# A two-layer gated transformer kernel: routing gates moved to GpSimd, norms split over two engines, the order of the work redrawn

### What is the reference?

```python
x = x + tanh(g_xattn[0]) * L0_xattn(ln(x), ctx)   # slot attention, 3 iterations, GRU update
x = x + tanh(g_ffn[0])   * L0_ffn(ln(x))          # 8 linear experts 128x128, top 2
x = x + tanh(g_xattn[1]) * L1_xattn(ln(x), ctx)   # attention, 256 keys
x = x + tanh(g_ffn[1])   * L1_ffn(ln(x))          # 8 experts 128->512->128, gelu, top 2
# L0_ffn:  top_val, top_idx = top_k(x @ gate_w.T, 2); w = softmax(top_val)
#          out = sum over the two of w * (x @ We[top_idx])
```

### What was edited?

First layer's routing: `max_index` stays on VectorE; the masks and gates go to GpSimd, in another form. VectorE's expert sums use two accumulators. Each norm's odd tile goes to VectorE, its even tile stays on ScalarE. The GRU state weights get their own semaphore and are transposed ahead of the input weights. The last expert's output is gated, transposed, added and stored in two halves. All four engines' lists are ordered anew.

```diff
+            # GpSimd
+            def route_masks(s):
+                pool.wait_ge(dve_done[s], DVE_AT["ix"])
+                pool.wait_ge(half_tg_ready, 2)
+                pool.tensor_copy(ixf[:, tiles(s), :], ix[:, tiles(s), :]).then_inc(pool_done[s], 1)
+                pool.wait_ge(pool_done[s], POOL_AT["ixf"])
+                for q, n in ((q1, 0), (q2, 1)):
+                    for t in range(MT * s, MT * s + MT):
+                        last = pool.tensor_scalar(q[:, t, :], iota8[:, :], ixf[:, t, n:n + 1], half_tg[:, 2:3], ALU.is_equal, ALU.mult)
+                    last.then_inc(pool_done[s], 1)
+                pool.wait_ge(pool_done[s], POOL_AT["q2"])
+                pool.tensor_tensor(gw1[:, tiles(s), :], q2[:, tiles(s), :], q1[:, tiles(s), :], ALU.subtract).then_inc(pool_done[s], 1)
+                pool.tensor_tensor(gw0[:, tiles(s), :], q1[:, tiles(s), :], q2[:, tiles(s), :], ALU.add).then_inc(pool_done[s], 1)
+            def route_gates(s):
+                pool.wait_ge(act_done[s], ACT_AT["tanh"])
+                pool.wait_ge(pool_done[s], POOL_AT["qd"])
+                pool.tensor_tensor(gw1[:, tiles(s), :], gw1[:, tiles(s), :], over(td[:, tiles(s)], NE), ALU.mult).then_inc(pool_done[s], 1)
+                pool.wait_ge(pool_done[s], POOL_AT["qt"])
+                pool.tensor_tensor(gw0[:, tiles(s), :], gw0[:, tiles(s), :], gw1[:, tiles(s), :], ALU.add).then_inc(pool_done[s], 1)
...
             # GpSimd's list, its part around the first routing
-            split_down(3); we0_high(); slot_rstd(3, 2); split_up(4); norm_rstd(0, 1); we0_low(); norm_rstd(1, 1)
-            gate_low(); split_down(4); split_up(5); split_down(5); sum_experts(0, 0); slot_rstd(2, 3)
+            split_down(3); split_up(4); slot_rstd(3, 2); gate_low(); split_down(4); split_up(5); half_gate()
+            we0_low(); norm_rstd(0, 1); norm_rstd(1, 1); route_masks(0); route_gates(0); sum_experts(0, 0)
+            route_masks(1); route_gates(1); sum_experts(0, 1); slot_rstd(2, 3); sum_experts(1, 0); norm_rstd(0, 2)
...
             # ScalarE
             def normalise(s, k):
-                act.wait_ge(dve_done[s], DVE_AT["norm", k])
-                for t in range(MT * s, MT * s + MT):
-                    last = act.activation(xn_tok[:, t, :], x_tok[:, t, :], ACT.Identity, scale=rs[:, k, t:t + 1],
-                                          bias=nmr[:, k, t:t + 1])
-                last.then_inc(act_done[s], 1)
+                t = MT * s
+                act.wait_ge(dve_done[s], DVE_AT["offset", k])
+                act.activation(xn_tok[:, t, :], x_tok[:, t, :], ACT.Identity, scale=rs[:, k, t:t + 1],
+                               bias=nmr[:, k, t:t + 1]).then_inc(act_done[s], 1)
...
             # VectorE
+            def normalise_odd(s, k):
+                t = MT * s + 1
+                dve.wait_ge(pool_done[s], POOL_AT["rstd", k])
+                dve.scalar_tensor_tensor(xn_tok[:, t, :], x_tok[:, t, :], mv[:, k, t, 0:1],
+                                         rs[:, k, t:t + 1].to_broadcast([P, D]), ALU.subtract, ALU.mult).then_inc(dve_done[s], 1)
-            def route_masks(s): ...
-            def route_gates(s): ...
             def add_experts(s, j):
...
-                for e in range(GE):
-                    if e > 0:
-                        dve.wait_ge(dve_done[s], DVE_AT["expert", j, e - 1])
-                    dve.scalar_tensor_tensor(x_tok[:, t, :], SC(s)[:, e * D:(e + 1) * D], gw0[:, t, e:e + 1], x_tok[:, t, :],
-                                             ALU.mult, ALU.add).then_inc(dve_done[s], 1)
+                dve.scalar_tensor_tensor(x_tok[:, t, :], y[0], w[0], x_tok[:, t, :], ALU.mult, ALU.add).then_inc(dve_done[s], 1)
+                dve.tensor_scalar(odd_acc[:, t, :], y[1], w[1], None, ALU.mult).then_inc(dve_done[s], 1)
+                dve.wait_ge(dve_done[s], DVE_AT["expert", j, 0])
+                dve.scalar_tensor_tensor(x_tok[:, t, :], y[2], w[2], x_tok[:, t, :], ALU.mult, ALU.add).then_inc(dve_done[s], 1)
+                dve.wait_ge(dve_done[s], DVE_AT["expert", j, 1])
+                dve.scalar_tensor_tensor(odd_acc[:, t, :], y[3], w[3], odd_acc[:, t, :], ALU.mult, ALU.add).then_inc(dve_done[s], 1)
             def finish_experts(s):
...
+                dve.tensor_tensor(x_tok[:, tiles(s), :], x_tok[:, tiles(s), :], odd_acc[:, tiles(s), :], ALU.add).then_inc(dve_done[s], 1)
...
-            gate_output(15); add_sum(1); store_sum(1)
+            add_sum(1); last_output(0); last_output(1); store_sum(0, 1); store_sum(1, 1)
...
             # TensorE
-            def gru_transposes():
-                pe.wait_ge(ld_gru, 32)
-                ...
-            vec_a_(); slot_query_keys(); context_columns(0); first_columns(1); first_columns(0); gru_transposes()
-            slot_keys(0); hidden(0, 1); rstd_rows(0, 1); hidden(1, 1); rstd_rows(1, 1); value_gates(); vectors()
+            context_columns(0); vec_a_(); slot_query_keys(); state_transposes(); input_transposes(); slot_keys(0)
+            first_columns(1); first_columns(0); value_gates(); hidden(1, 1); hidden(0, 1); rstd_rows(1, 1)
...
-            down(62); down(63); sum_tokens(1); last_tokens(1)
+            sum_tokens(1); down(62); down(63); last_tokens(0, 1); last_tokens(1, 1)
```

More of the change, by code:

```diff
@@ L214, in flamingo_gated_two_layer_kernel @@
             "vecA_ps", "vecA_ready", "mq_ps", "mq_ready", "bias_ready", "dve_step"))
-        wT_ps, wT_ready, gxw_ps, gxw_ready = (sem(n) for n in ("wT_ps", "wT_ready", "gxw_ps", "gxw_ready"))
+        wihT_ps, wihT_ready, whhT_ps, whhT_ready, gxw_ps, gxw_ready = (sem(n) for n in (
+            "wihT_ps", "wihT_ready", "whhT_ps", "whhT_ready", "gxw_ps", "gxw_ready"))
         ctxT_ps, ctxT_ready, kq_ps, kq_ready = (sem(n) for n in ("ctxT_ps", "ctxT_ready", "kq_ps", "kq_ready"))
@@ L263, in flamingo_gated_two_layer_kernel @@
                             "slots"),
[L264 to L268, removed]
+            "x1", ("st", 1), ("mv", 1), ("ve", 1), "vo", ("offset", 1), ("norm", 1), ("low", 1),
+            "lg", "m8", "dl", "ix",
+            *[("expert", j, e) for j in range(MT) for e in range(GE)], "x2_odd", "x2",
+            ("st", 2), ("mv", 2), ("ve", 2), ("offset", 2), ("norm", 2), "attn_max", "attn_inv", "x3",
+            ("st", 3), ("mv", 3), ("ve", 3), ("offset", 3), ("norm", 3), ("low", 3))
         POOL_AT = numbered(
-            *each_iteration("rst"), ("rstd", 1), ("pair", 0), ("sum", 0), ("pair", 1), ("sum", 1),
+            *each_iteration("rst"), ("rstd", 1), "ixf", "q1", "q2", "qd", "qs", "qt", "gw", ("pair", 0), ("sum", 0), ("pair", 1), ("sum", 1),
             ("rstd", 2), ("rstd", 3))
@@ L373, in _ @@
                 load_gates(k)
-            store_half(1)
-            sp.wait_ge(stored, 32)
+            for c in range(2):
+                t2 = slice(HT + MT * c, HT + MT * c + MT)
+                sp.wait_ge(o_ready, 2 + c)
+                sp.dma_start(out_v[:, t2, :], o_tok[:, t2, :]).then_inc(stored, 16)
+            sp.wait_ge(stored, 48)
         @block.gpsimd
@@ L658, in _ @@
[L658 to L672, removed]
@@ L683, in _ @@
-            normalise(2, 3); gelu(28); norm_high(2, 3)
-            for n in range(29, 32):
+            context_columns(0); context_squares(0); input_weights(); state_weights(); first_slots(1); first_slots(0)
+            slot_keys(0); value_gates(); hidden(1, 1); rstd_rows(1, 1); vectors(); hidden(0, 1); context_columns(1)
+            rstd_rows(0, 1); context_squares(1); exps(1, 1); attn_weights(); exps(0, 1); slot_keys(1); first_slots(2)
+            update_columns(1, 1); attn_key_weights(); update_columns(0, 1); reset_gate(1, 1); hidden(2, 1)
@@ new lines, in _ @@
+            reset_gate(0, 1); first_slots(3); update_gate(1, 1); rstd_rows(2, 1); gates(); update_gate(0, 1)
+            candidate(0, 1); hidden(3, 1); candidate(1, 1); squares(0, 2); rstd_rows(3, 1); squares(1, 2)
+            hidden(0, 2); exps(2, 1); exps(3, 1); hidden(1, 2); rstd_rows(0, 2); exps(0, 2); rstd_rows(1, 2)
+            update_columns(2, 1); exps(1, 2); reset_gate(2, 1); gate_high(); update_columns(0, 2)
+            update_columns(3, 1); reset_gate(0, 2); update_gate(2, 1); update_columns(1, 2); update_gate(0, 2)
@@ new lines, in _ @@
+            candidate(0, 2); candidate(2, 1); reset_gate(3, 1); reset_gate(1, 2); squares(0, 3); update_gate(1, 2)
+            squares(2, 2); hidden(0, 3); candidate(1, 2); rstd_rows(0, 3); update_gate(3, 1); squares(1, 3)
+            hidden(2, 2); candidate(3, 1); exps(0, 3); hidden(1, 3); rstd_rows(2, 2); rstd_rows(1, 3); exps(2, 2)
+            exps(1, 3); squares(3, 2); update_columns(0, 3); reset_gate(0, 3); hidden(3, 2); update_gate(0, 3)
+            candidate(0, 3); update_columns(1, 3); rstd_rows(3, 2); update_columns(2, 2); reset_gate(1, 3); exps(3, 2)
@@ new lines, in _ @@
+            folded_values(); update_gate(1, 3); candidate(1, 3); attn_keys(0); normalise(0, 1); norm_high(0, 1)
```

(159 more changed lines are left out.)

203 lines of the change are left out of this document (85 added, 118 removed).

### Where does the old version spend its time?

How to read it: one execution, slowest core, us unless ns; L and a number is a source line. 1 busy time by engine, 2 the same in 40 slices (tenths; PEclk the granted TensorE clock), 3 DMA queues, 4 the chain that set the end, 5 groups by cost and what they waited for, 6 DMA issues and landing times.

```text
span 226.1 us, 3471 instructions
## 1 busy us (share of the span) xinstructions
PE 202.4 (90%) x1025; PEld 161.0 (71%) x1025; DVE 175.8 (78%) x550; ACT 167.0 (74%) x391; POOL 94.0 (42%) x112
## 2 busy tenths in 40 slices
PE   0998999999978676998899998997999899999993
PEld 0686889888857455875688876765877788888861
DVE  2648687787899999799899999954879667676663
ACT  3495884697456366677987797799997698999970
POOL 3535669935546646112102346695142003222220
PEclk9999999999999999999999999999999999999998
DMA  4696420321100400000001601200000131071001
GB/s 130 183 198 187 116 74 0 88 56 46 48 0 3 139 0 3 0 3 0 0 0 45 193 1 46 94 3 0 0 0 4 35 107 46 0 183 53 0 0 46
DMA packets 15336, 12.05 MB, mean 53 GB/s; under 512 B 1678, under 2 KB 12230, under 8 KB 15318
## 3 DMA queue, kind: packets, MB, share of 16 engines
q1 hardware_dynamic: 15318, 11.84, 19.2%
HBM read 11.28 MB, written 0.56 MB: 52 GB/s over the span
## 4 chain that ended last, share of the span: by engine, by line
PE 56%; DVE 24%; ACT 11%; issue 6%; DMA 1%; POOL 0%; ACTq 0%; DVEq 0%; POOLq 0%
PE PS L1332 13%; PE PS L1068 5%; PE PS L1069 5%; PE PS L1070 5%; PE PS L1186 4%; DVE hl L967 4%; DVE x_tok L910 4%; PE PS L1063 3%; PE PS L1161 3%; ACT hh L649 2%; PE PS L1146 2%; ACT c_tok L652 2%; PE PS L1198 2%; PE PS L1199 2%; PE PS L1283 2%
## 5 line engine op out<-in xcount | busy, mean ns | idle before, releaser
L967 DVE TENSOR_TENSOR hl<-c_tok,hh 128x512 fp32r<-128x512 f32 x64 | 47.6, 746 | 17.4 <-ACT c_tok L652 16.9
L649 ACT ACTIVATE hh<-PS,vec 128x512 fp32r<-128x512 f32 x64 | 44.1, 690 | 10.6 <-PE PS L1070 6.4
L652 ACT ACTIVATE c_tok<-PS,vec 128x512 f32<-128x512 f32 x64 | 43.9, 686 | 0.7 <-DVE hl L967 0.7
L478 POOL TENSOR_TENSOR late<-late 128x512 f32<-128x512 f32 x12 | 19.7, 1641 | 42.1 <-DVE late L980 41.9
L1332 PE MATMUL PS<-hh,w2h 128*128 128x512 f32 x64 | 27.4, 429 | 2.6 <-DVE hl L967 2.4
L1068 PE MATMUL PS<-xh,w1h 128*128 128x512 f32 x64 | 26.0, 406 | 1.7 <-ACT c_tok L652 1.0
L1069 PE MATMUL PS<-xl,w1h 128*128 128x512 f32 x64 | 25.3, 396 | 0.0
L1332 PE MATMUL PS<-hh,w2l 128*128 128x512 f32 x64 | 25.3, 395 | 0.0
L1070 PE MATMUL PS<-xh,w1l 128*128 128x512 f32 x64 | 25.2, 394 | 0.0
L1332 PE MATMUL PS<-hl,w2h 128*128 128x512 f32 x64 | 25.1, 392 | 0.0
L460 POOL TENSOR_TENSOR rs<-ve,neg_half 128x2 f32<-128x2 f32 x12 | 9.5, 792 | 36.5 <-DVE ve L838 36.5
(11 more groups left out here) (225 smaller groups left out, 498.9 us busy)
## 6 DMA issues: line engine op xcount, KB each, us to landing
wbc<-gates_dram SPq DMA_DIRECT2D x16, 256.0 KB, 3.5
w1r<-in_L_ffn_W SPq DMA_DIRECT2D x8, 256.0 KB, 2.6
w2r<-in_L_ffn_W SPq DMA_DIRECT2D x8, 256.0 KB, 2.8
x_tok<-in_x SPq DMA_DIRECT2D x2, 256.0 KB, 3.4
c_tok<-in_ctx SPq DMA_DIRECT2D x2, 256.0 KB, 3.7
late<-in_L_xattn_Wo SPq DMA_DIRECT2D x1, 512.0 KB, 6.4
wbc<-in_L_ffn_We SPq DMA_DIRECT2D x1, 512.0 KB, 6.5
out_x<-pn_tok SPq DMA_DIRECT2D x2, 256.0 KB, 2.4
```

What stands on the lines that cost most here:

```text
L478: pool.tensor_tensor(acc[:, half_cols(h)], acc[:, half_cols(h)], yg[k % 2], ALU.add).then_inc(y1_added, 1)
L649: act.activation(hh[n % NH][:, :], up_bank(n), ACT.Gelu, bias=b)
L652: act.activation(hx[n % 2], up_bank(n), ACT.Gelu, bias=b).then_inc(gelu_ready, 1)
L967: dve.tensor_tensor(hl[n % NH][:, :], hx[n % 2], hh[n % NH][:, :].bitcast(f32), ALU.subtract).then_inc(hl_ready, 1)
```

### How fast was the old version?

| what | value |
|---|---|
| median of 3 runs | 228.39 us (228.3 to 228.4) |
| the profiled execution's own time | 227.86 us |
| span of the profile | 226.1 us |
| granted TensorE clock, mean | 0.995 of full |
| TensorE matmul (PE) busy | 202.4 us, 90% |
| VectorE (DVE) busy | 175.8 us, 78% |
| ScalarE (ACT) busy | 167.0 us, 74% |
| GpSimd (POOL) busy | 94.0 us, 42% |
| from 20 to 60 us: PE, DVE, ACT, POOL busy | 39.96, 31.66, 27.87, 28.30 of 40 us |
| from 60 to 80 us: PE, DVE, ACT, POOL busy | 15.56, 18.97, 10.36, 11.19 of 20 us |
| from 80 to 110 us: PE, DVE, ACT, POOL busy | 24.60, 26.39, 21.64, 8.19 of 30 us |
| from 110 to 210 us: PE, DVE, ACT, POOL busy | 96.95, 79.09, 86.78, 34.89 of 100 us |

### Did it help?

Run time went down by 2.7%.

The changed kernel takes 221.99 us (221.86 to 222.40) beside 228.34 us for the kernel before: ratio 0.9728, 95% interval 0.9711 to 0.9745, or 6.2 us less. The profiled execution took 221.86 us, its span is 220.0 us.

The account below looks back on a forecast made before the run. TensorE was taken to bound 20 to 60 us and from 110 us on, VectorE's routing and expert sums 60 to 80 us. 228.4 - 2.2 - 0.9 - 0.5 - 0.6 = 224.2 us, range 221.0 to 228.2.

Parts of the forecast that it names:

- the start: At the kernel's start, the state weights' copy, coming earlier by about one copy, lets the first hidden product begin earlier: 0.5 us.
- the middle: Between 60 us and 110 us: moved gates, 2.2 us net, and norms split over two engines, 0.9 us.
- That VectorE bounds the stretch: From 60 to 80 us VectorE is busy 18.97 of 20 us; the chain of waits runs through its routing and expert sums.
- That little is to gain from 110 us on: From 110 us on TensorE is busy nearly without a gap, so changes on other engines gain little there.
- The gates: Routing of both sequences: 4.1 us leave VectorE, which takes over some 1.5 us of other work; 2.2 us net gain.
- The norms: Two tiles took ScalarE 0.78 us in a row, side by side half; two or three norms on the path: 0.9 us.
- The expert sums: Routing stretch: one further VectorE addition per sequence, counted with the norms' odd tiles as some 1.5 us; no gain of their own.
- The tail: At the end, gating in halves overlaps the transposes and the addition of the sum leaves the tail: 0.6 us.
- The way to slower: GpSimd halves the tanh gate late, delaying the first sequence's slot addition and all behind by up to 4 us: near 230.0 us.

### Why was the prediction right, and where its terms were not?

The forecast was 224.2 us with a range of 221.0 to 228.2 us; 221.99 us lies in it. 4.2 us of gain were forecast, 6.2 us measured. The kernel became faster in the stretch where it was said to, but the reasons were only in part the right ones, and that the sum came as near is in part luck: the start gave nothing that can be seen, and the middle, put at 3.1 us, gave 5.5 us.

**The main cause.** Between 60 us and the first gelu the change takes 5.8 us of busy time from VectorE (44.60 to 38.82 us) without giving it back as waiting (idle 3.9 us before, 4.8 us after); that is 4.8 us of the 6.1 us of the span. By an estimate further down some 4.5 of the 5.8 us were stalls beside GpSimd's work. It takes the moves and the new order together. With the new order and tail but the three moves undone the kernel took 228.54 us (ratio 1.0014, 0.9986 to 1.0042): no gain. With the three moves put into the old order it took 231.07 us (ratio 1.0112, 1.0055 to 1.0168): a loss, of which some 2.2 us come from two weight splits that this run moved on GpSimd to where VectorE works beside them; but up to the first gelu, ahead of these splits, it gained nothing either (108.86 us, 108.45 us before, 103.64 us in the changed kernel). Each alone cut VectorE's busy time in the stretch, to 40.8 and 41.9 us, and each gave it back as idle time, 7.9 and 7.0 us. On the chain of waits other engines took VectorE's place: with the order alone ScalarE, 10.1 us of the stretch (4.8 us before), 4.0 us of them pairs of norm tiles; with the moves alone GpSimd, 9.0 us (none before). With both, ScalarE has 3.5 us and GpSimd 2.6 us. Each of these chains is read from one execution.

**That VectorE bounds the stretch: right for the kernel before, but its load alone does not set the time.** Before, VectorE had 24.0 of the 48.5 us of the chain there. The two kernels with 3.8 and 2.75 us less of its busy time were no faster up to the first gelu. In the changed kernel TensorE is the busier one (39.84 against 38.82 of 43.64 us) and has 18.2 us of the chain, VectorE 16.7 us.

**That little is to gain from 110 us on: not so.** There sequences 2 and 3 take the same way between the gelus of units 0 and 32. The changed kernel needs 63.5 us from the one gelu to the other, 0.7 us less than before; with the gates alone put back it needs 65.0 us, with the norms alone 64.4 us, with all three moves undone 66.8 us. So the moves are worth something there too, as far as single traces show it, and the new order without them would have lost.

**The gates, 2.2 us net: the same number, but not the same thing.** With the gates alone back on VectorE the changed kernel took 224.19 us, 2.2 us more. The prediction's 2.2 us were what is left of 4.1 us of gates when 1.5 us that VectorE takes over for norms and sums are taken off, and another 0.4 us that it gives no name. Of the 4.1 us some 1.8 us were stalls and not work: in the kernel with the gates alone put back, where no GpSimd operation stands beside them, they took VectorE 1.4 and 0.9 us. And what it takes over is nearer 2.5 us in the changed kernel's trace (six odd tiles 0.26 us apart, two additions of 0.45 to 0.5 us). So the agreement is luck. The prediction also let GpSimd's latency go with one sentence, that VectorE has other work meanwhile. That is true of the new list, where seven operations fill 2.4 us of GpSimd's 2.9 us, and false of the old one, where VectorE waited 1.65 and 1.54 us for the gates. The step that failed is that each move was priced as if it kept its price in any order.

**The norms, 0.9 us: somewhat low.** With both tiles back on ScalarE alone the kernel took 223.63 us, 1.5 us more by the ratios. The prediction counted two or three pairs of tiles on the path. In the trace of before one pair stands on the chain up to the first gelu; in the new order without the split it is four. ScalarE also has a share in the gelu stretch, where such a pair of tiles took it 0.87 us between two gelus.

**The expert sums: left out of the sum.** Four sums took 1.51 us in a dependent row, and start 0.26 us apart in two interleaved ones. With the row put back alone the kernel took 222.43 us; the 0.4 us are not resolved. All three moves undone at once cost 6.5 us, one at a time 4.1 us: the rest shows only in combination.

**Stalls that the prediction counted as work.** In the trace of before some of VectorE's operations were long where GpSimd worked beside them. The multiply that makes one gate took 1.00 us beside a weight split on GpSimd, and 0.28 us when GpSimd was free (GpSimd and VectorE, from two views):

```profile
75.11 1.27 POOL L451 TENSOR_TENSOR w2l<-w2r,w2h 128x512 fp32r<-128x512 f32 x1
75.41 1.00 DVE L892 TENSOR_SCALAR wag<-td,neg_half_tg,half_tg 128x2 f32<-128x2 f32 x1
...
81.86 0.28 DVE L892 TENSOR_SCALAR wag<-td,neg_half_tg,half_tg 128x2 f32<-128x2 f32 x1
```

The output bias took 2.31 us beside a 2.35 us subtraction on GpSimd, both ending within 0.1 us of each other, and 0.29 us in the changed kernel, where it comes just after it. With that one GpSimd call moved into a gap of the old kernel the time fell from 228.3 to 227.43 us (ratio 0.9960, 0.9943 to 0.9977). The Trainium skill, page "SBUF — State Buffer", section "Who interferes with whom", states that VectorE and GpSimd share one pair of ports under an exclusive lock, that a VectorE operation needs it when it has two inputs in SBUF or runs in a two-port mode, and that the second to come is then blocked for the whole instruction. These traces agree: 2.31 us against 0.28 us for the same instruction, while an operation with one input in PSUM kept its 0.41 us beside a split, at 75.07 us. One case differs: in the changed kernel the output bias took its 0.29 us inside a 0.74 us operation of GpSimd on 128x2 elements, which had come first.

Eight operations of VectorE were long in this way between 60 us and the first gelu, 6.4 us together, and each ended within 0.1 us of the GpSimd operation beside it; undisturbed they take 1.7 us, so by estimate 4.7 us were stall. In the changed kernel some 0.2 us of it is left. So by the same estimate about 4.5 of the 5.8 us of busy time that VectorE lost were stalls, and only the rest is moved work. The new order is enough to end them, as with the order alone some 0.3 us of stall is left too; but the time was 228.54 us there, so their end is not the gain by itself.

**The start, 0.5 us: the wrong wait.** The prediction let TensorE's first product with the state weights begin as soon as their copy ends. In the kernel before the product began at 10.61 us, just behind the copy. The copy came earlier, as forecast, at 9.31 us instead of 10.03 us, and the product still began later, because TensorE's new list puts other matmuls ahead of it; from 7.38 us on the chain of waits stays on TensorE. The changed kernel:

```profile
9.31 0.49 ACT L531 ACTIVATE whhT<-PS 128x384 f32<-128x384 f32 x1
...
12.32 1.03 PE L1193 MATMUL PS<-slots,whhT 128*128 128x256 f32 x4
```

In the five traces with the new start the product begins between 11.09 and 12.46 us, in the three with the old start between 10.61 and 11.44 us. The first scaled scores come between 14.17 and 15.58 us with the new start (15.39 us in the changed kernel) and between 14.22 and 14.95 us with the old one (14.22 us in the kernel before), so no gain shows. The start alone was not run.

**The tail, 0.6 us: right.** After the last gelu it took 8.05 us before and 7.31 us after; it is 7.29 to 7.37 us in all five traces with the halved last output and 8.04 or 8.05 us in the three without it. The tail alone was not run.

**The way to slower did not come.** The prediction feared that GpSimd would halve the tanh gate too late. GpSimd halved it at 61.65 to 62.10 us, and the first slot addition that needs it ran at 62.77 us straight behind other work of VectorE, with no wait for GpSimd. It came 2.9 us later than before, because the new list finishes that sequence later, and was still followed by an earlier first expert sum.

### What carries over to other kernels?

Moving small operations to an idle engine does not make them faster; it pays when the engine that sets the time has other work, ready and in its list, for as long as the detour takes (here 2.9 us for a set of gates). So price a move together with the list it is put into: here the order alone gave nothing, the moves in the old order gave nothing where they were to act, and both gave 2.7%. Before counting an operation's length as work, look what GpSimd did beside it: an instruction that took 2.31 us was a 0.28 us instruction that waited. The same holds for an experiment: two weight splits moved out of the way landed beside other work of VectorE and cost some 2.2 us, which looked like the price of the moves.

### What was not expected of the hardware?

TensorE's granted clock fell to half, the 1.2 GHz level, for some 3.5 us in the changed kernel's routing stretch, after TensorE had stood idle twice, for 0.41 us and 1.10 us, waiting for VectorE (busy time by window, columns as above):

```profile
76.00:77.00 1.00, 1.00 (x6) 0.82 (x5) 1.00 (x7) 0.81 (x3) 0.76 (x3) 0.98 0.00 0
77.00:78.00 1.00, 1.00 (x4) 0.81 (x3) 1.00 (x4) 0.00 (x0) 0.89 (x3) 0.50 0.00 0
78.00:79.00 1.00, 1.00 (x3) 0.74 (x3) 1.00 (x5) 0.11 (x1) 0.92 (x4) 0.50 0.00 0
```

The expert matmuls started 0.43 us apart there instead of 0.23 us, and they stand on the chain of waits. Still it seems to cost little, though one execution at full clock does not show it: of the changed kernel's four timed executions the one with a mean granted clock of 1.000 took 222.4 us, the three at 0.990 to 0.992 took 221.86 to 222.07 us. GpSimd's four `tensor_scalar` operations on 8 elements took 1.63 us, 0.41 us each, more than half of the gates' 2.9 us, while its `tensor_tensor` on 16 elements took 0.22 us.
